# Cross-attention kernel: the last group's output projection summed chunk by chunk of its input in five PSUM banks

**Trace summary.** How to read it: one execution, slowest core, us unless ns; L and a number is a source line. 1 busy time by engine, 2 the same in 40 slices (tenths; PEclk the granted TensorE clock), 3 DMA queues, 4 the chain that set the end, 5 groups by cost and what they waited for, 6 DMA issues and landing times.

```text
span 757.5 us, 17963 instructions
## 1 busy us (share of the span) xinstructions
PE 719.0 (95%) x5700; PEld 584.0 (77%) x5700; DVE 469.6 (62%) x1185; ACT 331.9 (44%) x859; POOL 303.6 (40%) x325
## 2 busy tenths in 40 slices
PE   7897989999999999999999999999999999997946
PEld 7694747888878888887888887888888787875636
DVE  3624367667675757575767667576757576767551
ACT  2323553635454535435354545463544535363310
POOL 7222342535353434435253435343443525354410
PEclk9897989999999999999999999999999999999967
DMA  9889323216161717153341617171716244262011
GB/s 364 337 133 175 91 67 104 67 38 153 35 162 34 173 37 166 44 124 87 98 114 53 151 38 157 28 173 37 166 44 135 75 100 109 62 141 57 22 55 35
DMA packets 75142, 80.31 MB, mean 106 GB/s; under 512 B 11352, under 2 KB 74072, under 8 KB 74208
## 3 DMA queue, kind: packets, MB, share of 16 engines
q1 hardware_dynamic: 75104, 79.82, 41.6%
HBM read 36.07 MB, written 10.49 MB: 61 GB/s over the span
## 4 chain that ended last, share of the span: by engine, by line
PE 88%; DVE 5%; DMA 3%; issue 2%; ACT 1%; SPq 0%; POOLq 0%; POOL 0%; DVEq 0%; ACTq 0%
PE bank L366 20%; PE bank L368 18%; PE bank L367 18%; PE bank L498 6%; PE bank L471 6%; PE bank L489 5%; PE bank L438 4%; PE bank L439 3%; PE bank L440 3%; DMA w_tmp<-Wk_ip_dram 3%; PE bank L524 2%; PE bank L554 1%; PE bank L407 1%; PE bank L457 1%; DVE prod L1037 1%
## 5 line engine op out<-in xcount | busy, mean ns | idle before, releaser
L1379 POOL TENSOR_TENSOR e_lo<-expT,e_hi 73x512 fp32r<-73x512 f32 x160 | 207.3, 1300 | 342.7 <-ACT e_hi L715 342.7
L1037 DVE TENSOR_TENSOR prod<-bank,expT 78x512 f32<-78x512 f32 x160 | 109.1, 682 | 66.3 <-PE bank L368 52.7
L761 ACT ACTIVATE expT<-bank 73x512 f32<-73x512 f32 x160 | 94.1, 588 | 108.6 <-PE bank L471 108.5
L366 PE MATMUL bank<-att_hi,wo_lo 128*128 128x256 f32 x400 | 118.3, 296 | 7.7 <-DVE y L1144 5.5
L366 PE MATMUL bank<-x_hi,wq_lo 128*128 128x256 f32 x400 | 114.5, 286 | 5.0 <-issue 4.0
L368 PE MATMUL bank<-att_hi,wo_hi 128*128 128x256 f32 x400 | 114.3, 286 | 0.0
L367 PE MATMUL bank<-att_lo,wo_hi 128*128 128x256 f32 x400 | 114.3, 286 | 0.0
L367 PE MATMUL bank<-x_lo,wq_hi 128*128 128x256 f32 x400 | 113.9, 285 | 0.0
L368 PE MATMUL bank<-x_hi,wq_hi 128*128 128x256 f32 x400 | 113.7, 284 | 0.0
L715 ACT ACTIVATE e_hi<-expT 73x512 fp32r<-73x512 f32 x160 | 100.3, 628 | 24.1 <-PE bank L368 24.0
L1025 DVE TENSOR_REDUCE rowmax<-bank 128x4 f32<-128x292 f32 x160 | 73.0, 458 | 31.5 <-PE bank L440 29.8
(11 more groups left out here) (141 smaller groups left out, 1367.9 us busy)
## 6 DMA issues: line engine op xcount, KB each, us to landing
stack<-q_hi SPq DMA_DIRECT2D x160, 128.0 KB, 4.0
x_in<-xT_dram SPq DMA_DIRECT2D x17, 640.0 KB, 5.5
stack<-q_lo SPq DMA_DIRECT2D x80, 128.0 KB, 3.9
y<-xT_dram SPq DMA_DIRECT2D x80, 128.0 KB, 4.5
yT_dram<-y SPq DMA_DIRECT2D x80, 128.0 KB, 1.7
w_tmp<-Wk_dram SPq DMA_DIRECT2D x2, 1280.0 KB, 8.5
w_tmp<-Wk_ip_dram SPq DMA_DIRECT2D x1, 2560.0 KB, 20.4
w_tmp<-Wv_dram SPq DMA_DIRECT2D x1, 2560.0 KB, 8.8
```

The source lines that it names most:

```text
L366: nc.tensor.matmul(out, w_lo, v_hi, start=start, stop=False)
L761: act.activation(expT[0:T, p % RING, :, :], st_ps[0:T, :].rearrange("p (a s) -> p a s", a=2), ACT.Exp, scale=SCALE).then_inc(s["exp_done"], 1)
L1037: dve.tensor_tensor(prod[:, p % 2, :, :], gram_ps[0:UROWS, :].rearrange("p (a s) -> p a s", a=2), expT[0:UROWS, p % RING, :, :], ALU.mult) ...
L1379: pool.tensor_tensor(e_lo[:, p % LBUF, :, :], expT[0:T, p % RING, :, :], e_hi[:, p % EBUF, :, :].bitcast(F32), ALU.subtract).then_inc(s["e ...
```

**Timings so far.**

| what | value |
|---|---|
| median of 3 runs | 758.83 us (757.07 to 761.07) |
| profiled execution: its time | 759.45 us |
| its span in the profile | 757.5 us |
| TensorE matmul busy (PE) | 719.0 us (95%) |
| VectorE (DVE) / ScalarE (ACT) / GpSimd (POOL) busy | 469.6 / 331.9 / 303.6 us |
| 720 to 725 us: PE busy, granted clock | 1.83 of 5.00 us, 0.87 |
| 730 to 735 us: PE busy, granted clock | 2.88 of 5.00 us, 0.55 |
| 735 to 740 us: PE busy, granted clock | 2.00 of 5.00 us, 0.50 |
| 745 to 750 us: PE busy, granted clock | 3.96 of 5.00 us, 0.74 |

**Reference program.**

```python
# x (2, 2048, 640), context (2, 77, 1024): 73 text tokens and 4 image tokens; 20 heads of 32
q = heads(x @ W_q); k_t, v_t = heads(text @ W_k), heads(text @ W_v)
probs_t = softmax(q k_t * Dh**-0.5)
text_out = probs_t @ v_t
qsem = l2norm(probs_t @ text)              # per head, over 1024
sem = qsem @ l2norm(image).T
probs_ip = softmax(q k_ip * Dh**-0.5 + 0.5 * sem) * mask
ip_out = probs_ip @ v_ip
out = (text_out + ip_out) @ W_out + b_out + x
```

**Modification.** For the last group, the output is no longer computed one output chunk at a time over all five k, but one k at a time into five banks: `out_part(h, k)` adds what value chunk k gives to all five output chunks, and waits only for that chunk's low part. The parts stand between the image chunks in TensorE's order, and the image chunks use banks 1 and 6 in turn. To write the last steps in another order, each engine's schedule is split into `first`, `body` and `last`; elsewhere in it every engine's order stays. `text_values` gets one more wait in all groups.

```diff
+        last_spread_ps = (bank[1], bank[6])
+        last_out_ps = [bank[i][:, 0:TOK] for i in (5, 0, 2, 3, 4)]
...
             def text_values(g, b, c):
 
                 after(pe, "value_copied", g, KC, c)
+                after(pe, "exp_done", g, PAIRS, 2 * c + 2)
...
-            def spread(h, tb, c):
+            def spread(h, tb, c, last):
 
                 if c == 0:
                     after(pe, "wthi_done", h, 1, 1)
                     after(pe, "wtlo_done", h, 1, 1)
-                after(pe, "att_done", h, KC, c)
-                out = spread_ps
+                if last:
+                    after(pe, "att_done", h, KC, c - 1)
+                    if c == 1:
+                        after(pe, "prod_done", h, PAIRS, PAIRS)
+                else:
+                    after(pe, "att_done", h, KC, c)
+                out = last_spread_ps[c % 2] if last else spread_ps
...
+            def out_part(h, k):
+
+                after(pe, "attlo_done", h, KC, k + 1)
+                if k == 0:
+                    after(pe, "fin_done", h, KC, 0)
+                    after(pe, "mtlo_done", h, 1, 1)
+                    after(pe, "value_copied", h, KC, KC)
+                    after(pe, "exp_done", h, PAIRS, PAIRS)
+                for c in range(KC):
+                    cols = slice(c * P, (c + 1) * P)
+                    mm = three(last_out_ps[c], wo_hi[:, k, cols], wo_lo[:, k, cols], att_hi[:, k, :],
+                               att_lo[:, k, :], k == 0, k == KC - 1)
+                    if k == KC - 1:
+                        mm.then_inc(s["y_done"], 1)
...
+            def last(n, o, q):
...
+                gram_before(o, PAIRS - 1)
+                values_before(o, KC - 1)
+                output(o, 2)
+                sums_before(o, KC - 1)
+                statistics(o)
+                output(o, 3)
+                output(o, 4)
+                weights(o)
+                image(o, 0)
+                image(o, 1)
+                part(o, 0)
+                image(o, 2)
+                part(o, 1)
+                image(o, 3)
+                part(o, 2)
+                image(o, 4)
+                part(o, 3)
+                part(o, 4)
...
-                dve.tensor_tensor(att[:, c, :], att[:, c, :], spread_ps[:, 0:TOK], ALU.mult)\
+                dve.tensor_tensor(att[:, c, :], att[:, c, :], out[:, 0:TOK], ALU.mult)\
                     .then_inc(s["scaled_done"], 1)
...
-                dve.scalar_tensor_tensor(out=y[:, c, :], in0=out_ps, scalar=bias[:, c:c + 1],
+                dve.scalar_tensor_tensor(out=y[:, c, :], in0=last_out_ps[c] if last else out_ps, scalar=bias[:, c:c + 1],
                                          in1=y[:, c, :], op0=ALU.add, op1=ALU.add).then_inc(s["fin_done"], 1)
```

More of the change, by code:

```diff
@@ L16 @@
 from contextlib import ExitStack
+from dataclasses import dataclass
 import numpy as np
@@ L200, in build, with group, run @@
         block = ctx.enter_context(nc.Block())
[L202 to L212, removed]
+        @dataclass
+        class Group:
+            g: object
+            b: object
+            nb: object
+            tb: object
+            two: bool
+        def group(g):
+            batch = [h // GB if 0 <= h < G else None for h in (g, g + 1, g - 1)]
+            return Group(g, *batch, 0 <= g - 2 < G)
+        STACKED = 16 * 3 * (KC - 1)
+        MAXIMA = 16 * 2
+        def run(eng, first, body, last, between=None):
+            first(group(0))
             if between:
                 between()
-            one(1)
-            return one
-        STACKED = 16 * 3 * (KC - 1)
-        MAXIMA = 16 * 2
[L220 to L231, removed]
+            body(group(1))
+            with eng.Fori(2, GB - 1) as g:
+                body(Group(g, 0, 0, 0, True))
+            for g in (GB - 1, GB):
+                body(group(g))
+            with eng.Fori(GB + 1, G - 1) as g:
+                body(Group(g, 1, 1, 1, True))
+            last(group(G - 1), group(G), group(G + 1))
         def pair_heads(p):
@@ L300, in _ @@
             sp.dma_start(wo_tmp[:, :, :], Wo).then_inc(s["wo_loaded"], 16)
[L302 to L351, removed]
@@ new lines, in queries, with residual, stored @@
+            def queries(n, c):
+                if n.nb is not None:
+                    if c < KC - 1:
+                        after(sp, "s_done", n.g, KC * TT, (KC + c) * TT + 1)
+                    else:
+                        after(sp, "st_done", n.g, PAIRS, PAIRS)
+                    load_queries(c)
+            def residual(n, c):
+                if n.tb is not None:
+                    load_residual(n.g - 1, c)
+            def stored(n, c):
+                if n.two and c >= 2:
+                    store(n.g - 2, c)
+                if n.tb is not None and c < 2:
+                    store(n.g - 1, c)
@@ new lines, in next_input, with maxima, body @@
+            def next_input(n):
+                if n.nb is not None:
+                    after(sp, "xhi_done", n.g, 1, 2)
+                    after(sp, "xlo_done", n.g, 1, 2)
+                    load_x(n.g + 2)
+            def maxima(n):
+                if n.nb is not None:
+                    after(sp, "st_done", n.g, PAIRS, PAIRS)
+                    load_maxima(n.g + 1)
+            def body(n):
+                stored(n, 3)
+                stored(n, 2)
+                queries(n, 0)
+                next_input(n)
+                queries(n, 1)
+                residual(n, 0)
+                residual(n, 2)
+                queries(n, 2)
+                residual(n, 1)
+                residual(n, 3)
+                stored(n, 4)
+                queries(n, 3)
+                residual(n, 4)
+                maxima(n)
+                stored(n, 0)
+                stored(n, 1)
+                queries(n, 4)
@@ new lines, in first @@
+            def first(n):
+                queries(n, 0)
+                next_input(n)
+                queries(n, 1)
+                queries(n, 2)
+                queries(n, 3)
+                maxima(n)
+                queries(n, 4)
+            def last(n, o, q):
+                stored(n, 3)
+                stored(n, 2)
+                residual(n, 0)
+                residual(n, 2)
+                residual(n, 1)
+                residual(n, 3)
+                stored(n, 4)
+                residual(n, 4)
+                stored(n, 0)
+                stored(n, 1)
+                stored(o, 3)
+                stored(o, 2)
+                residual(o, 0)
+                residual(o, 2)
+                residual(o, 1)
+                residual(o, 3)
+                stored(o, 4)
+                residual(o, 4)
+                stored(o, 0)
+                stored(o, 1)
+                stored(q, 3)
+                stored(q, 2)
+                stored(q, 4)
@@ L353, in between @@
             def between():
                 sp.wait_ge(s["wolo_done"], 1)
-            run(sp, body, between)
+            run(sp, first, body, last, between)
             for c in range(KC):
@@ L588, in _ @@
                 pe.wait_ge(s[n], v)
[L590 to L706, removed]
@@ new lines, in statistics, with weights, image, part @@
+            def statistics(n):
+                if n.tb is not None:
+                    turn_stat(n.g - 1)
+            def weights(n):
+                if n.tb is not None:
+                    turn_weights(n.g - 1)
+            def image(n, c):
+                if n.tb is not None:
+                    spread(n.g - 1, n.tb, c, n.b is None)
+            def part(n, k):
+                out_part(n.g - 1, k)
+            def output(n, c):
+                if n.two and c >= 2:
+                    out_chunk(n.g - 2, c)
+                if n.tb is not None and c < 2:
+                    out_chunk(n.g - 1, c)
@@ new lines, in body @@
+            def body(n):
+                project(n, 0)
+                st(n, 0)
+                gram_before(n, PAIRS - 1)
+                values_before(n, KC - 1)
+                st(n, 1)
+                score(n, 0, 0)
+                output(n, 2)
+                st(n, 2)
+                values(n, 0)
+                sums_before(n, KC - 1)
+                gram(n, 0)
+                statistics(n)
+                st(n, 3)
+                project(n, 1)
+                st(n, 4)
+                score(n, 0, 1)
+                output(n, 3)
+                gram(n, 1)
+                score(n, 1, 0)
+                project(n, 2)
+                score(n, 1, 1)
+                gram(n, 2)
+                sums(n, 0)
+                st(n, 5)
+                project(n, 3)
+                gram(n, 3)
+                output(n, 4)
+                score(n, 2, 0)
+                st(n, 6)
+                gram(n, 4)
+                weights(n)
+                score(n, 2, 1)
+                sums(n, 1)
+                values(n, 1)
+                st(n, 7)
+                image(n, 0)
+                project(n, 4)
+                image(n, 1)
```

(404 more changed lines are left out.)

296 lines of the change are left out of this document (65 added, 231 removed).

**Forecast.** It took TensorE to bound the kernel, with only the last group's tail acting. Between 4.8 us less (half clock) and 8.5 (full clock back) it took 7 less, allowed 0 to 2 for waits, and forecast 752.2 us, between 748.5 and 756.0.

**After the run.** Change in run time: -1.1%.

The changed kernel takes 752.58 us (median of 10 runs, 745.82 to 755.87) against 759.58 us before (10 runs, 757.07 to 763.78): a ratio of 0.989, 95% interval 0.986 to 0.992. A second set of its runs gave 751.05 against 759.47 us, ratio 0.9885 (0.9829 to 0.994).

What follows compares the result with a forecast made beforehand.

Steps and rivals of the forecast that it cites:

- two cases for the clock: Last group's tail: 4.8 us less if the clock stays at 0.50, 8.5 less if full clock returns near 739.5 us.
- 7 less: Whole kernel: the gain in us taken between 4.8 and 8.5, as full clock earlier returned some 8 us after TensorE became dense.
- the 0 to 2 us that it allowed for added waits: All groups: cost allowed for one more TensorE wait per value chunk, already met by the order, 80 times in the kernel.
- The start of the output: Last group: part 0 starts once low part 0 is there, near 731.0 us, where the output had started at 739.22.
- What fills the waits between the images: Last group: parts 0 to 2 fill TensorE's waits for images 2 to 4; no separate size given.
- half clock to the end: Last group: five parts of 3.2 us plus three images of 0.9 make 18.7; span 752.7 us, 4.8 less.
- full clock back 11.5 us after image chunk 0: Last group: full clock near 739.5 us, parts 2 to 4 take 1.8 each; span 749.0 us, 8.5 less.
- the way to a slower kernel: All groups: added waits stall TensorE 0.1 us each, 8 in all, against a tail gain of 5; 762 us; slower: chance 0.03.
- 2.26 us from the last finish to the end of the span: Kernel's end: the time after VectorE's last finish was to stay at 2.26 us, as before the change.

**Why the prediction was right, and where its steps missed.**

The time came out as forecast: 752.2 us predicted, 752.58 measured. Not every step was right, and that the number fits so closely is partly luck. The prediction worked out two cases for the clock, 4.8 and 8.5 us less, and took 7 less as a value between them; in both profiles of the changed kernel the tail shrank by more than either case. Nor does it write out the step from 7 less to 752.2: 7 less than its median before, 758.83, is 751.8, and 7 less than its profiled run, 759.45, is 752.45, each without the 0 to 2 us that it allowed for added waits.

**The main cause** is that TensorE no longer stands and waits in the last group's tail, where nothing else can run beside it. The tail here is the stretch from the first matmul of image chunk 0 to the end of the span. The profile shows 11.18 us without a matmul in it before and 5.50 after (5.78 in a second profile): 5.7 us less, where the median gains 7.0. Three kinds of wait went: 2.3 us for VectorE's finishes in the shared output bank (with one output bank per chunk and nothing else of the change in the tail, 8.92 us without a matmul are left and the kernel takes 754.7 us), 2.2 for the last low part (GpSimd's remainder of a value chunk, `att_lo`), and 3.9 between the image chunks. Against these 8.4 us stand 1.75 for the first low part, 0.2 for the last one and 0.8 more behind the last matmul. The second cause follows from the first: with fewer waits the granted clock is back at full sooner, and the same 95 matmuls take 3.4 us less (4.7 in the second profile).

**The start of the output.** The prediction had the first part (what one value chunk adds to all five output chunks) start 3.0 us after image chunk 0, once the first low part is made. It measured 2.93 us, against 11.20 before.

**What fills the waits between the images.** The prediction credited only the parts that stand between the images, and left the second image bank out. That was incomplete. With the parts all behind the images and two image banks, the kernel takes 748.93 us; with one image bank and the parts between them, 749.09 us; with neither, 753.5 us. The time without a matmul in the tail is 4.10, 5.19 and 7.41 us. Each does the other's job, and the two together (752.58 and 751.05 us in two sets, 5.50 and 5.78 us without a matmul) are not seen to be better than one. By the median alone they aren't clearly better than neither.

**The clock.** The prediction took two cases: half clock to the end, 4.8 us less, and full clock back 11.5 us after image chunk 0, 8.5 us less. In two profiles it came back 9.05 and 6.1 us after it, where it had come back only 19.5 us after it before, and the tail shrank by 9.0 and 10.1 us. So the mechanism was right, and in these two profiles the clock's return came earlier than placed. The same 95 matmuls took 18.30 us before and 14.95 or 13.57 after. That the waits cause the half clock was shown by filling them: the kernel before, with 84 spare matmuls in its idle times, 56 of them in the tail, kept the clock at 1.00 and fell from 759.47 to 755.02 us, the tail from 29.48 to 25.01. The Trainium skill, page "TensorE: Matmul & The Clock Gate", section "Part 1: The HAM clock gate", says that the array's clock is gated by how busy TensorE has been recently, and that the number of slow matmuls varies from run to run. The traces here agree, with 0.50 granted after the waits, 1.00 when they are filled, and two lengths of half clock in two profiles of one kernel.

**Why the median gains 7.0 where the profiled tail shrank by 9.0 and 10.1.** Over the changed kernel's 14 runs in two sets, the span goes with the mean granted clock: six runs at 0.970 to 0.977 have spans of 743.9 to 750.1 us, and eight at 0.965 to 0.967 have 750.0 to 753.8. Both profiles are of the first six (746.1 and 747.4 us). Seven runs of the kernel before at 0.966 have 757.5 to 759.3. So at a like mean clock the middle runs are 758.9 - 751.3 = 7.6 us apart, of which the vanished waits are 5.7. An estimate: 0.010 of mean clock over 750 us is 15 us more at half clock, and in the second profile 13.3 us follow the clock's return, so the eight may have stayed at half clock through most of the tail, near the prediction's first case (a span of 752.7 us). None of them was profiled, and where their half clock lies stays open.

**The added waits.** The prediction allowed 0 to 2 us for one more wait at every value chunk, and named 8 us of them as the way to a slower kernel. The steady group takes 40.88 us before and 40.90 after, and image chunk 0 of the last group starts at 728.02 us before and 728.05 in the second profile: they cost nothing that shows.

**The end.** The prediction kept 2.26 us from the last finish to the end of the span. It is 2.86 (2.87 in the second profile). The five finishes now follow one another within 2.05 us and their five stores are issued one after another in 2.48, so that the last issue ends 0.95 us after the last finish, where it ended 0.36 after it before. This mis-sized term is worth 0.6 us.

**What to carry to other kernels.**

The last round of a software pipeline (a loop in which one step works on several groups at once) has no neighbour to hide its waits, so it deserves an order and buffers of its own: banks that were busy in the steady state stand free there. Count the time without a matmul in that stretch, and count the matmuls' own time apart from it, since waits also slow the work that follows through the clock. When two edits cover the same wait, try each alone before keeping both.

**What the runs showed of the hardware.**

Adding work made a kernel faster: 84 independent matmuls put into idle times took the time from 759.47 to 755.02 us (ratio 0.9942, 0.9915 to 0.9969), as the granted clock stayed at 1.00 and the same output chunks of 15 matmuls, 3.6 us at half clock, took 2.0.

The return to full clock is not fixed: in two profiles of the changed kernel TensorE's unbroken work starts 2.93 and 2.95 us after image chunk 0, and full clock came 6.1 and 3.1 us after that start.
